# Deformable convolution on one core: block endings spread over more taps, VectorE written out, middle stage by pairs of tiles

## What was changed

In the third stage the first evacuation moves from tap 3, tile 0 to tap 2, tile 3, and the others follow one tile sooner. The eight leaky steps and sums of a block, in taps 3 and 4 until now, are spread over taps 3 to 7, except for the last block. VectorE's part of the stage is written out in full instead of looping over two blocks. In the second stage the leaky step, the transposes and the copies of their results are done for two tiles at once, and the chain that computes the sampling places has five linked steps instead of six, with the taps' own shifts folded into the bias and no grid loaded. At the seam of the first two stages, the first four tiles are scaled and three of them added during the last chunk of the first stage, the last table writes are issued from another queue, and the second half of the first sampling plan is computed after six tiles.

```diff
-        CHAIN = 7
+        CHAIN = 6
...
+                for half, (j0, n) in enumerate(HALVES):
+                    sp.wait_ge(y_copied, (CHUNKS - 1) * CHUNK + 6 + j0 + n)
+                    table_writes(sp, table1, y_stage, CHUNKS - 1, half, table1_written[half])
...
+                pe.wait_ge(y_copied, TILES + 6)
+
+            def on_scalar(act, near):
...
                         if j >= 2:
-                            copy_y(c, j - 2)
+                            copy_y(c, j - 2, written=not last)
...
+                        if last and j >= CHUNK - NEAR_AHEAD:
+                            near(j - (CHUNK - NEAR_AHEAD))
...
                 chunk(CHUNKS - 2, plans=True)
-                chunk(CHUNKS - 1)
+                chunk(CHUNKS - 1, last=True)
                 for j in (CHUNK - 2, CHUNK - 1):
-                    copy_y(CHUNKS - 1, j)
-                modulation(1)
-
-            def on_vector(dve):
+                    copy_y(CHUNKS - 1, j, written=False)
+                return lambda: modulation(1)
+
+            def on_vector(dve, add_far):
...
+                        if last and j >= CHUNK - FAR_AHEAD:
+                            add_far(j - (CHUNK - FAR_AHEAD))
...
-                chunk(CHUNKS - 1)
-                plan(1)
+                chunk(CHUNKS - 1, last=True)
+                return lambda: plan(1)
...
+            PAIRS = (CHUNK + 1) // 2
+            PAIR_AT = {c * CHUNK + min(2 * k + 1, CHUNK - 1): c * PAIRS + k
+                       for c in range(CHUNKS) for k in range(PAIRS)}
+
+            def pair_tiles(pair):
+
+                c, k = divmod(pair, PAIRS)
+                return c, 2 * k, min(2, CHUNK - 2 * k)
+
+            def tiles_to(pair):
+                c, j, n = pair_tiles(pair)
+                return c * CHUNK + j + n
+
+            def pair_bank(pair):
+                at = 512 * (3 + pair % 2)
+                return psum_t[:, at:at + 512].rearrange("p (k n) -> p k n", k=KT2)
...
             def near_bank(t):
-                at = 512 * (5 + t % 2)
+
+                at = 512 * (6 if t < NEAR_AHEAD else 5 + t % 2)
                 return psum_t[:, at:at + 2 * C_MID]
...
+                def transpose_h(pair):
+                    c, j, n = pair_tiles(pair)
+                    pe.wait_ge(h_ready, tiles_to(pair))
+                    if pair >= 2:
+                        pe.wait_ge(h_t_ready, tiles_to(pair - 2))
+                    for i in range(n):
+                        for kt in range(KT2):
+                            last = nc.tensor.transpose(pair_bank(pair)[:, kt, i * P:(i + 1) * P],
+                                                       h_buf(c)[:, j + i, kt * P:(kt + 1) * P], ident[:, :])
+                    last.then_inc(h_transposed, n)
...
-                    if t < TILES:
-                        transpose_h(t)
+                    if t in PAIR_AT:
+                        transpose_h(PAIR_AT[t])
...
             def on_scalar(act, begin_unit, begin_upper):
                 def near(t):
+                    if t == 0:
+                        act.wait_ge(y_copied, 6 + (CHUNKS - 1) * CHUNK + 7)
+                    if t == NEAR_AHEAD:
+                        act.wait_ge(y_copied, 6 + TILES)
+                    if t in (0, PLANNED):
+                        act.wait_ge(chain1, (1 + t // PLANNED) * PLAN_STEPS_1)
                     act.wait_ge(gathered[t % SLOTS], (t // SLOTS + 1) * 16)
-                    if t >= 2:
+                    if 1 <= t < NEAR_AHEAD:
+                        act.wait_ge(lines_ready, t)
+                    if t > NEAR_AHEAD:
                         act.wait_ge(lines_ready, t - 1)
                     nc.scalar.activation(near_bank(t), gather1[:, t % SLOTS, 0:2 * C_MID], ACT.Identity,
                                          scale=weights1[:, 0, t:t + 1]).then_inc(near_scaled, 1)
...
-                def copy_h_t(t):
-                    c, j = divmod(t, CHUNK)
-                    act.wait_ge(h_transposed, t + 1)
+                def copy_h_t(pair):
+                    c, j, n = pair_tiles(pair)
+                    act.wait_ge(h_transposed, tiles_to(pair))
                     if c:
-                        act.wait_ge(convolved, (c - 1) * len(BANDS) + ((j + 1) * P - 1) // BAND + 1)
-                    nc.scalar.activation(h_t[:, :, j * P:(j + 1) * P],
-                                         t_slot(t).rearrange("p (k n) -> p k n", k=KT2),
-                                         ACT.Copy).then_inc(h_t_ready, 1)
...
+                def activate(pair):
+                    c, j, n = pair_tiles(pair)
+                    dve.wait_ge(sampled1, tiles_to(pair))
+                    v = h_buf(c)[:, j:j + n, :]
                     nc.vector.scalar_tensor_tensor(out=v, in0=v, scalar=SLOPE, in1=v,
-                                                   op0=ALU.mult, op1=ALU.max).then_inc(h_ready, 1)
+                                                   op0=ALU.mult, op1=ALU.max).then_inc(h_ready, n)
...
+                    yx = where_sb[:, c * CHUNK:c * CHUNK + n, 0:2].unsqueeze(3).to_broadcast([P, n, 2, TAPS])
+                    link(nc.vector.tensor_tensor(s.rearrange("p t (a k) -> p t a k", k=TAPS),
+                                                 offs[:, 0:n, 0:2 * TAPS].rearrange("p t (a k) -> p t a k", k=TAPS),
+                                                 yx, ALU.add), at + 1)
+                    link(nc.vector.tensor_scalar(k, s, -0.5, HEIGHT - 1.5, ALU.max, ALU.min), at + 2)
+                    link(nc.vector.tensor_scalar(k, k, ROUND, ROUND, ALU.add, ALU.subtract), at + 3)
+                    link(nc.vector.tensor_tensor(s, s, k, ALU.subtract), at + 4)
                     link(nc.vector.scalar_tensor_tensor(out=axis(corner, n, 0), in0=axis(corner, n, 0),
                                                         scalar=float(WIDTH), in1=axis(corner, n, 1),
-                                                        op0=ALU.mult, op1=ALU.add), at + 6)
+                                                        op0=ALU.mult, op1=ALU.add), at + 5)
...
+                def run(late_plan):
+                    dve.wait_ge(bias_ready, 1)
+                    for t in range(TILES + 1):
+                        if t == PLAN_AT:
+                            late_plan()
+                        if FAR_AHEAD <= t < TILES:
+                            add_far(t)
+                        if t:
+                            add_lower(t - 1)
+                        if t < TILES:
+                            add_upper(t)
+                        if t - 1 in PAIR_AT:
+                            activate(PAIR_AT[t - 1])
+                        c, j = divmod(t, CHUNK)
+                        if j == 11 and c:
+                            place(c - 1)
+                        if j == 1 and c >= 2:
+                            modulate(c - 2)
+                    modulate(CHUNKS - 2)
+                    begin_units()
+                    place(CHUNKS - 1)
+                    modulate(CHUNKS - 1)
+
+                return add_far, run
...
+            def in_full(step, after=0, first=0):
+
+                for r in range(first, ALL_TAPS + after):
+                    step(0, r)
...
-            EVACUATE = {3: {0: 0, 1: 1, 2: 2, 3: 3}}
-            RELU = {3: {2: 0, 3: 1}, 4: {0: 2, 1: 3}}
-            RESIDUAL = {3: {3: 0}, 4: {0: 1, 1: 2, 2: 3}}
+            EVACUATE = {2: {3: 0}, 3: {0: 1, 1: 2, 2: 3}}
+            RELU = {3: {2: 0}, 4: {0: 1, 2: 2}, 5: {0: 3}}
+            RESIDUAL = {5: {2: 0}, 6: {0: 1, 2: 2}, 7: {0: 3}}
+            LAST_RELU = {3: {2: 0, 3: 1}, 4: {0: 2, 1: 3}}
+            LAST_RESIDUAL = {3: {3: 0}, 4: {0: 1, 1: 2, 2: 3}}
...
-                        for table, op in ((RELU, relu), (RESIDUAL, residual)):
+                        spread = ended < ALL_TAPS - 1
+                        for table, op in ((RELU if spread else LAST_RELU, relu),
+                                          (RESIDUAL if spread else LAST_RESIDUAL, residual)):
                             if i in table.get(r % TAPS, ()) and exists(it, ended):
                                 op(it, ended, table[r % TAPS][i])
 
-                return begin_units, lambda: position(dve, step, after=5, first=2)
+                return begin_units, lambda: in_full(step, after=5, first=2)
```

More of the change, by code:

```diff
@@ L46 @@
 PLANNED = CHUNK * TAPS
+NEAR_AHEAD = 4
+FAR_AHEAD = 3
+PLAN_AT = 6
 BEGUN = 2 * GROUP_TILES
@@ L57, in pixel_constants @@
     where[1:] = np.stack([y, x, first], -1).reshape(TILES, P, 3)
-    grid = np.zeros((TILES + 1, P, 2 * TAPS), np.float32)
+    tap_at = np.zeros((1, 3 * TAPS), np.float32)
     for k in range(TAPS):
-        grid[1:, :, k] = (y + k // 3 - 1).reshape(TILES, P)
-        grid[1:, :, TAPS + k] = (x + k % 3 - 1).reshape(TILES, P)
-    return where.transpose(1, 0, 2).copy(), grid.transpose(1, 0, 2).copy()
+        tap_at[0, k] = k // 3 - 1.5
+        tap_at[0, TAPS + k] = k % 3 - 1.5
+    return where.transpose(1, 0, 2).copy(), tap_at
```

(115 more changed lines are left out.)

28 lines of the change are left out of this document (3 added, 25 removed).

## What the kernel has to compute

```python
def _dcnv2(x, w_off, b_off, w, b, k, pad):
    om = conv(x, w_off) + b_off
    oy, ox, mask = om[:, :P], om[:, P:2 * P], sigmoid(om[:, 2 * P:])
    sy, sx = oy + base_y, ox + base_x
    val = _bilinear(x, sy, sx) * mask[:, None]
    return einsum('ncphw,ocp->nohw', val, w.reshape(w.shape[0], C, P)) + b
def _bn_lrelu(x, g, b, m, v):
    y = (x - m) * (g / sqrt(v + EPS)) + b
    return where(y > 0, y, SLOPE * y)
h = _bn_lrelu(_dcnv2(x, w_off1, b_off1, w1, b1, 1, 0), ...)
h = _bn_lrelu(_dcnv2(h, w_off2, b_off2, w2, b2, 3, 1), ...)
return x + h
```

## The kernel as it stood

| What | Before |
| --- | --- |
| median of 3 runs | 3175.01 us (3172.33 to 3175.93) |
| the profiled execution: its time, its span | 3181.72 us, 3179.9 us |
| busy in the span: TensorE, VectorE, ScalarE, GpSimd | 96%, 87%, 79%, 53% |
| third stage, 1100 to 3000 us: TensorE, VectorE, ScalarE busy | 1879.51, 1734.75, 1589.10 us of 1900 |
| second stage, 419.14 to 637.39 us: VectorE's leaky step, 128x256 | 104 of them, 416 ns each |
| third stage, 800 to 3000 us: VectorE's leaky step and sum, 128x512 | 152 of each, 683 ns each |
| third stage, 1100 to 3000 us: granted TensorE clock, DMA share | 1.00, 0.98 |
| between the first and second stage, 303 to 330 us: TensorE busy | 12.15 of 27 us |

### Its profile

One profiled execution on the slowest core, in us unless ns is written; L12 is line 12 of the kernel. 1 busy time (PEld: TensorE's weight loads), 2 busy tenths in 40 slices (PEclk: granted clock), 3 DMA queues, 4 the chain that ended last, 5 costly groups with the idle time before them and its releaser, 6 DMA issues.

```text
span 3179.9 us, 52201 instructions
## 1 busy us (share of the span) xinstructions
PE 3045.7 (96%) x15660; PEld 2472.5 (78%) x15660; DVE 2755.8 (87%) x4830; ACT 2510.6 (79%) x4736; POOL 1681.7 (53%) x1701
## 2 busy tenths in 40 slices
PE   6997888989999999999999999999999999999998
PEld 6997445558888888888888888888888888888888
DVE  5545899978999998998999998999989999999987
ACT  3665677778888888888888888888888888888886
POOL 0001444456656666566566666566666665666652
PEclk8999899989999999999999999999999999999999
DMA  8998999999999999999999999999999999999994
GB/s 310 322 339 299 352 349 332 334 332 398 373 357 378 368 362 376 365 365 379 359 370 377 357 372 374 356 381 367 359 379 363 364 368 350 362 362 352 367 347 174
DMA packets 432939, 1124.82 MB, mean 354 GB/s; under 512 B 42908, under 2 KB 173084, under 8 KB 432848
## 3 DMA queue, kind: packets, MB, share of 16 engines
q0 software_dynamic: 244672, 891.09, 75.1%
q1 hardware_dynamic: 116944, 161.19, 14.4%
q10 hardware_dynamic: 71232, 71.57, 6.5%
HBM read 1003.70 MB, written 137.04 MB: 359 GB/s over the span
## 4 chain that ended last, share of the span: by engine, by line
PE 69%; DVE 17%; issue 6%; ACT 5%; DMA 2%; ACTq 1%; DVEq 0%; SPq 0%; POOLq 0%
PE psum_t L1269 49%; PE psum_t L1256 9%; PE psum_t L386 5%; PE psum_t L697 4%; DVE arena L1190 4%; DVE val_first L1198 2%; DVE z_sb L1212 2%; DVE val_lo L1205 2%; DVE arena L835 1%; ACT val_hi L1153 1%; ACT psum_t L1139 1%; DMA arena<-w 1%; ACT z_sb L1162 1%; PE psum_t L682 1%; DVE arena L859 1%
## 5 line engine op out<-in xcount | busy, mean ns | idle before, releaser
L1125 POOL DMA_INDIRECT arena<-table,plan_in x1521 | 1516.2, 997 | 968.6 <-DVE arena L1198 419.0
L1269 PE MATMUL psum_t<-val_hi,w_hi 128*128 128x512 f32 (+2 forms) x3096 | 1240.4, 401 | 1.8 <-ACT z_sb L1162 0.5
L1269 PE MATMUL psum_t<-val_hi,w_lo 128*128 128x512 f32 (+2 forms) x3096 | 1200.2, 388 | 0.0
L1269 PE MATMUL psum_t<-val_lo,w_hi 128*128 128x512 f32 (+2 forms) x3096 | 1196.8, 387 | 0.0
L1139 ACT ACTIVATE psum_t<-arena,plan_in 128x512 f32<-128x512 f32 x1521 | 1044.1, 686 | 138.2 <-DVE arena L1190 133.9
L1190 DVE SCALAR_TENSOR_TENSOR arena<-arena,plan_in,psum_t 128x512 f32<-128x512 f32 x1521 | 1123.1, 738 | 10.6 <-ACT psum_t L1139 10.5
L1269 PEld LDWEIGHTS psum_t<-val_hi,w_hi 128*128 128x128 f32 x3096 | 582.6, 188 | 137.2 <-ACT z_sb L1162 36.2
L1269 PEld LDWEIGHTS psum_t<-val_hi,w_lo 128*128 128x128 f32 x3096 | 581.7, 188 | 121.1
L1205 DVE TENSOR_TENSOR val_lo<-psum_t,val_hi 128x1024 fp32r<-128x1024 f32 (+2 forms) x387 | 465.4, 1203 | 230.4 <-ACT val_hi L1153 230.3
L1269 PEld LDWEIGHTS psum_t<-val_lo,w_hi 128*128 128x128 f32 x3096 | 583.7, 189 | 102.9
L1153 ACT ACTIVATE val_hi<-psum_t 128x1024 fp32r<-128x1024 f32 (+2 forms) x387 | 390.0, 1008 | 281.2 <-PE psum_t L1256 281.0
(11 more groups left out here) (90 smaller groups left out, 2454.7 us busy)
## 6 DMA issues: line engine op xcount, KB each, us to landing
arena<-x SPq DMA_DIRECT2D x90, 512.0 KB, 8.3
table<-arena ACTq DMA_DIRECT2D x42, 896.0 KB, 8.3
out<-arena SPq DMA_DIRECT2D x136, 256.0 KB, 4.7
table<-arena ACTq DMA_DIRECT2D x42, 768.0 KB, 7.1
arena<-x SPq DMA_DIRECT2D x70, 384.0 KB, 6.3
arena<-table,plan_in POOLq DMA_INDIRECT x1521, 6.7
table<-table SPq DMA_DIRECT2D x32, 512.0 KB, 8.8
arena<-w POOLq DMA_DIRECT2D x2, 2304.0 KB, 13.9
```

Source lines behind the costliest of these rows:

```text
L1125: nc.gpsimd.indirect_dma_start(landing(r, i)[:, :], None, rows, bass.IndirectOffsetOnAxis(ap=row.bitcast(u32), axis=0))\
L1269: last = nc.tensor.matmul(psum_acc[:, oc, 0:n], a[:, w, oc * P:(oc + 1) * P], b[:, r % 2, kt, 0:n], start=(w == 0 and a is w2_hi and b is ...
```

## Expected

The prediction took TensorE to bound the third stage and VectorE the second; gains of 45 + 13 + 5 = 63 us would take the kernel from 3175 to about 3113 us, range 3085 to 3150 us.

## On the chip

Faster: a run takes 2.7% less time than it did.

The changed kernel takes 3089.4 us (median of 4 runs, 3087.46 to 3092.68), where the kernel before took 3174.8 us in the same comparison (3172.33 to 3175.93): a ratio of 0.9733, 95% interval 0.9716 to 0.975. The profiled execution spans 3090.7 us, 89.2 us less than the profiled execution before; by the medians it is 85.4 us.

| Stretch | Before, us | After, us | Less by |
| --- | --- | --- | --- |
| start to the last multiplication of the first stage | 303.6 | 302.3 | 1.3 |
| from there to the second stage's first transposes (the seam) | 8.6 | 2.1 | 6.5 |
| from there to the third stage's first multiplication | 383.2 | 364.7 | 18.5 |
| first to last multiplication of the third stage | 2480.2 | 2417.3 | 62.9 |

The account below looks back on a forecast made before the run.

Parts of the forecast that it names:

- 1.1 us back per block: Third stage, block's end: of about 1.6 us lost per block, about 1.1 returns; some 45 us over 42 boundaries.
- the lead: Third stage: VectorE's tap exceeds TensorE's a little for three taps, less than VectorE is ahead of the transposes.
- The two waits: Third stage, TensorE: weight loads wait for the evacuation, 34.5 us in all; transposes wait for VectorE's sampled lines, 22.9 us.
- Writing out, counted as zero: VectorE's third-stage loop written out: removes register work but adds code to fetch; counted as zero.
- The strongest way to the other side: Third stage: gathers compete with VectorE's code fetches, 0.25 us in each of 387 taps, 97 us, near 3209 us; slower 0.06.
- 13 us forecast: Second stage, bound by VectorE: shorter work over 13 chunks saves some 13 us after the coarser hand-over to TensorE.
- 0.9 us a chunk for leaky steps on pairs of tiles: Second stage: leaky steps at 416 ns a tile become 128x512 pairs at 683 ns, saving about 0.9 us a chunk.
- 0.3 for the shorter placing chain: Second stage: the shorter chain computing sampling places saves 0.3 us more a chunk.
- 5 us forecast: Seam of first and second stages: sampling that begins before the first stage ends saves about 5 us.

## Afterwards

### Why the prediction was right, and where its sizes were off

**The direction, the range and the main cause were right.** Forecast were 3113 us and 3085 to 3150; measured were 3089.4, some 4 us inside the lower end, and a gain of 85.4 us instead of 63. The main cause of the gain is the end of a block in the third stage: 62.9 of the 89.2 us by which the profiled execution became shorter lie between that stage's first and last multiplication. A block took 58.60 us and now takes 57.12, and TensorE, which sets the pace, waits for nothing there. With the evacuations late and VectorE's eight extra steps bunched, both as before, and all else changed, the stage took 2477.7 us; with the steps spread 2444.1; with the evacuations early as well 2417.3. So these two moves together are worth 60.4 of the 62.9 us.

**The step that was mis-sized most: 1.1 us back per block, 45 us in all.** It came to 1.5 us (62.9 over 42 boundaries). The rows had shown a loss of about 1.6 us a block, and the forecast counted on 1.1 of it without a reason for the rest. Its reading of VectorE was right: with two extra operations in a tap VectorE's tap took 6.55 us four times in a row, against 6.34 of TensorE's, and TensorE did not wait for it, so the lead was enough.

**The two waits were not two separate losses.** The forecast had the earlier evacuation end one wait and the spread steps the other. With the steps bunched again and the early evacuation kept, the third stage took 2508.1 us, 30.4 us longer than with both as before (2477.7). VectorE's unbroken 11.84 us of work between a tap's split and the last line that the transposes two taps later need was the longer path, and TensorE's 0.67 us for the evacuation lay inside it. Moving the evacuations forward put a third one ahead of ScalarE's half of the split, and VectorE's stretch began 0.6 us later. Once the steps were spread, TensorE's stop for the evacuation counted: with the evacuations alone put back late, the stage took 2444.1 us, 26.8 us more than with both changes. So spreading is the condition, and the earlier slot pays only with it.

**Writing out, counted as zero, was zero only against the loop of the kernel before.** With evacuations and extra steps both as before, the written-out VectorE left the stage at 2477.7 us, where the loop had 2480.2. But with the loop put back into the changed kernel the time was 3136.27 us: between one pass and the next, 18 times, VectorE stood some 4.5 us, with 1.23 MB moved by the instruction queue, and the stage grew by 2.6 us for each stop. With the same loop one pass further on the time was 3090.34 us, with 0.51 MB and no stop. The written-out code thus gained nothing over a well-placed loop, but saved 47 us against the loop where the rest of the change would have put it. That the forecast's zero did no harm is luck: kept as a loop at that place, VectorE's part would have taken 47 us of the gain.

**The strongest way to the other side did not occur.** The forecast feared that the gathers would compete with the fetches of VectorE's written-out code, at 0.25 us in each tap, 97 us in all; no row stood behind the 0.25. With VectorE written out the instruction queue moved 0.70 MB where it had moved 0.52, VectorE had no such stop in the third stage, and no wait for a gather is listed there, although the DMA share rose from 0.98 to 0.99.

**The second stage: 13 us forecast, 18.5 us measured, in part for another reason.** The forecast took VectorE as the bound and counted its shorter work: 0.9 us a chunk for leaky steps on pairs of tiles and 0.3 for the shorter placing chain. VectorE's busy time fell by 1.06 us a chunk, near that sum, but not in those parts. The 0.9 compared durations, 416 ns against 683, which overlap on VectorE; from start to start a single step takes 0.34 us and a pair 0.60, so that six pairs save 0.5 us, and the chain went from 2.51 to 2.02 us. Of the pairs' 0.5 us a chunk kept 0.27 (25.75 us without them, where the clock stayed up, 25.48 with them). With the pairs alone undone the median was 3091.55 us, 2 us more.

The rest of a chunk's 1.80 us is that VectorE stood 0.74 us less, and there the forecast left out TensorE's clock. Before the change TensorE was idle for 2.22 us ahead of a chunk's first convolution, and the granted clock was then 0.54 for the next 3.2 us, so that its first four multiplications took 2.89 us; after it the idle time is 1.78 us, the clock stays at 1.00, and they take 1.53 us. ScalarE waits for these multiplications, and VectorE for ScalarE. What the lower clock cost a chunk is estimated at 0.7 us (by this standing) to 1.2 us (two chunks of one execution at either clock, 26.95 and 25.75 us), and which part of the change keeps the clock up is open. The forecast read TensorE's 196.84 busy us as work and did not ask at which clock it ran, though the window's row gave 0.94.

**The seam: 5 us forecast, 6.5 us measured.** The time from the last multiplication of the first stage to the first transposes of the second fell from 8.6 to 2.1 us. In the changed kernel the first tiles are sampled before the first stage ends; no run undid this alone, so the cause is read from the timeline only.

### What to carry to other kernels

Two waits of the engine that sets the pace do not add up to what each removal gives: follow the longest unbroken stretch of work behind the later one, for a shorter stop may lie within it, and removing that alone can cost time. When an engine has extra work at a block's end, spread it until what its taps take too long stays within its lead, and look at what each moved operation now stands in front of. Start-to-start distances, not durations, say what one operation on two tiles saves over two. After any change to the code ahead of a loop, look for idle time that the profile puts down to "issue" once per pass, and at the megabytes of the instruction queue; a loop that moved can lose what the change gained.

### What the hardware showed that was not expected

- A loop on VectorE, unchanged in its body, stood still between passes at one place of the code (18 stops of some 4.5 us, 150 packets and 1.23 MB in the instruction queue) and not at another (62 packets, 0.51 MB, no stops). The bytes say that its code was loaded anew. The time differed by 46 us (3136.27 against 3090.34).
- In the second stage, idle times of 1.90 and 1.91 us ahead of the same convolution were followed by a granted clock of 1.00 once and of 0.59 once, in one execution: full speed and, for part of the stretch, the lower of the two levels, 1.2 instead of 2.4 GHz. The four multiplications took 1.53 and 2.74 us. In the kernel before, 2.22 us of idle time also had both outcomes (the four multiplications took 1.53 us from 392.66, 2.89 from 473.64), and in the changed kernel the clock fell after 2.08 and 1.96 us in two early chunks (2.36 and 2.15 us from 382.20 and 409.30). After 1.77 or 1.78 us, nine times in the changed kernel, it did not fall.
